# Attention rebuilt: two heads per 128 partitions, q and k as f16 high and low parts that stay on chip

**Profiler page.** One profiled execution on the slowest core, in us unless ns is written; L12 is line 12 of the kernel. 1 busy time (PEld: TensorE's weight loads), 2 busy tenths in 40 slices (PEclk: granted clock), 3 DMA queues, 4 the chain that ended last, 5 costly groups with the idle time before them and its releaser, 6 DMA issues. The chain is left out here.

```text
span 1579.7 us, 32733 instructions
## 1 busy us (share of the span) xinstructions
PE 1201.6 (76%) x11892; PEld 831.8 (53%) x11892; DVE 1161.8 (74%) x2338; ACT 671.2 (42%) x1532; POOL 566.8 (36%) x759
## 2 busy tenths in 40 slices
PE   2786659999998765538999993888888328999991
PEld 1453424444443533327988881444444228888881
DVE  7656766777772578777888774999899576788774
ACT  1452115666667365525555551111111124565550
POOL 6313410000000266413444442565657412544440
PEclk9997889999999887859999996999999658999996
DMA  4001840343300144312111113101110011111115
GB/s 148 1 1 40 132 109 10 52 56 47 42 2 1 58 134 137 104 54 65 47 40 45 41 41 117 41 27 37 31 34 14 16 59 47 44 43 43 43 41 170
DMA packets 63555, 87.58 MB, mean 55 GB/s; under 512 B 10658, under 2 KB 43490, under 8 KB 63330
## 3 DMA queue, kind: packets, MB, share of 16 engines
q1 hardware_dynamic: 53794, 63.77, 16.2%
q0 software_dynamic: 7488, 20.46, 4.1%
q10 hardware_dynamic: 2176, 2.10, 0.4%
HBM read 63.29 MB, written 22.81 MB: 55 GB/s over the span
## 5 line engine op out<-in xcount | busy, mean ns | idle before, releaser
L1432 ACT ACTIVATE ex_gelu<-ps,ex_biases 128x128 f32<-128x128 f32 x624 | 178.4, 369 | 202.5 <-PE ps L1389 202.5
L838 DVE TENSOR_REDUCE at_max_pieces<-ps 128x1 f32<-128x512 f32 (+3 forms) x384 | 189.9, 550 | 65.6 <-PE ps L686 50.3
L1389 PE MATMUL ps<-ex_gelu_parts,ex_weights 128*128 128x128 f16 x3744 | 223.2, 220 | 0.0
L820 ACT ACTIVATE expert_weights<-ps 128x512 f32<-128x512 f32 (+3 forms) x384 | 173.1, 491 | 114.1 <-PE ps L699 75.6
L1389 PEld LDWEIGHTS ps<-ex_gelu_parts,ex_weights 128*128 128x128 f16 x3744 | 213.5, 98 | 0.0
L1467 DVE COPY ex_weights<-expert_weights 128x2048 f16 (+1 forms) x234 | 199.8, 881 | 0.7 <-issue 0.7
L1365 POOL DMA_INDIRECT moe_out<-ex_out,slot_outputs x78 | 88.9, 1140 | 238.1 <-DVE ex_out L1502 238.1
L1359 POOL DMA_INDIRECT ex_rows<-moe_rows,slot_tokens x78 | 129.9, 1665 | 96.7 <-POOLq L1054 59.7
L150 POOL TENSOR_TENSOR newton<-rstd 128x4 f32<-128x4 f32 x36 | 10.5, 293 | 385.9 <-DVE rstd L144 383.9
L683 PE MATMUL ps<-expert_weights 96*128 96x512 bf16 (+3 forms) x384 | 117.9, 337 | 23.3 <-DVE at_max_pieces L838 16.0
L1389 PE MATMUL ps<-ex_yT,ex_weights 128*128 128x128 f16 x1872 | 121.2, 223 | 15.9 <-DVE ex_yT L1477 15.5
(11 more groups left out here) (249 smaller groups left out, 2198.6 us busy)
## 6 DMA issues: line engine op xcount, KB each, us to landing
ew_raw<-in_L_ffn_W SPq DMA_DIRECT2D x32, 512.0 KB, 3.7
expert_weights<-qk_parts SPq DMA_DIRECT2D x96, 128.0 KB, 6.8
qk_parts<-pr_parts SPq DMA_DIRECT2D x16, 384.0 KB, 2.5
moe_rows<-rt_rows SPq DMA_DIRECT2D x8, 512.0 KB, 3.0
re_expert_rows<-moe_out SPq DMA_DIRECT2D x16, 256.0 KB, 2.7
re_rotation<-in_c_rotation SPq DMA_DIRECT2D x16, 256.0 KB, 2.6
co_rows<-moe_out SPq DMA_DIRECT2D x16, 256.0 KB, 4.8
w_natural<-in_L_ffn_w SPq DMA_DIRECT2D x2, 1024.0 KB, 7.8
```

The source lines that it names most:

```text
L820: nc.scalar.activation(E[:, (s * NU + u) % 2, hh, j * P:GW], ps[:, SB + n % NSB, j * P:GW], ACT.Exp, scale=HD ** -0.5).then_inc(ex.sem, 1)
L838: nc.vector.tensor_reduce(mx[:, s % 2, hh * BT + i, bk:bk + 1], ps[:, max_bank(c), 0:width(pieces[n])], AX.X, ALU.max).then_inc(mxd.sem, 1)
L1389: last = pe.matmul(bank[:, mo * P:(mo + 1) * P], w[:, pw, k, mo * P:(mo + 1) * P], act[:, pa, k, :], start=(k == 0 and n == 0), stop=(k == ...
L1432: last = nc.scalar.activation(g32[:, n, c, :], bank[:, c * P:(c + 1) * P], ACT.Gelu, bias=bb[:, par, n, c:c + 1], scale=scale)
```

**Old kernel.**

| what | us |
|---|---|
| median of the runs | 1579.6 |
| profiled execution, span from first to last instruction | 1579.7 |
| weight turning and first normalization (120 to 129) | 9 |
| projection stage (129 to 237) | 108 |
| attention steps (237 to 518) | 281 |
| TensorE busy, whole span | 1201.6 |
| VectorE busy, whole span | 1161.8 |
| ScalarE busy, whole span | 671.2 |

**Reference program.**

```python
def _L0_attn_ref(h, Wq, bq, Wk, bk, Wv, bv, Wo, bo):
    B, S, H = h.shape                      # 2, 1024, 256
    nh, hd = 16, 16
    q = (h @ Wq.T + bq).reshape(B, S, nh, hd)
    k = (h @ Wk.T + bk).reshape(B, S, nh, hd)
    v = (h @ Wv.T + bv).reshape(B, S, nh, hd)
    scores = jnp.einsum('bqhd,bkhd->bhqk', q, k) / jnp.sqrt(jnp.float32(hd))
    causal = jnp.tril(jnp.ones((S, S), dtype=bool))
    scores = jnp.where(causal, scores, jnp.finfo(scores.dtype).min)
    attn = jax.nn.softmax(scores, axis=-1)
    o = jnp.einsum('bhqk,bkhd->bqhd', attn, v).reshape(B, S, H)
    return o @ Wo.T + bo
...
x = x + _L0_attn_ref(_layernorm(x, axis=-1), ...)
```

**Change tried.** The separate weight-turning phase is gone: the weights are turned and split into f16 high and low parts at the start of the attention phase, and so is the normalized x. Each tile of 128 tokens gets q and k in one bank (three f16 products per half, and the bias as one more matmul), tokens on partitions. ScalarE writes the f16 high part into a packed tile of 64 columns a head, GpSimd a second copy of it and the low part; TensorE turns the packed tile, two heads per 128 partitions, and VectorE and ScalarE copy the result into QT and KT, which stay on chip. The store to memory and the loads are gone. The maximum takes two f16 rows instead of three bf16 ones. Scores and maximum pieces contract 64 rows, of which the two heads of a pair use separate halves; one exponential covers two heads in two banks. Pieces, turned outputs and turned maxima share a ring of three banks; the pieces of the next step are spread over a whole step's units.

```diff
-Q_PARTS = (0, 0, 0, 1, 1, 2)
-K_PARTS = (0, 1, 2, 0, 1, 0)
-QK = HD * len(Q_PARTS)
+HR = 4 * HD
+HALF = HR
+MAXROWS = 2
+KONE = 64.0
+PACKS = 3
...
-def transpose_weights_phase(nc, m, a, sig):
...
+def y_turns(slot):
+
+    return 1 + min(NG - 1, (slot + 1) // 4)
...
+def pack_turns(tile):
+
+    return y_turns(tile + 2) + tile + 1
...
+        RB, NR = 4, 3
+        OB = 7
...
+        CHAIN = 10
...
+            if s == 0 and u < CHAIN:
+                return [(1, n) for n in FIRST_SHARE[2 * u + half]]
+            if u < CHAIN:
+                return [(s + 1, n) for n in LATER_SHARE[2 * (u + NU - CHAIN) + half]] if s + 1 < STEPS else []
+            return [(s + 2, n) for n in LATER_SHARE[2 * (u - CHAIN) + half]] if s + 2 < STEPS else []
...
+            for t in range(NT):
+                g, i = divmod(t, GT)
+                pool.wait_ge(hi.sem, t + 1)
+                nc.gpsimd.tensor_copy(again_view(t), hi_view(t)).then_inc(split.sem, 1)
+                pool.wait_ge(evac.sem, t + 1)
+                nc.gpsimd.tensor_tensor(lo_view(t), full[:, t % 2, :].rearrange("p (w h d) -> p w h d", w=2, h=NH),
+                                        hi_view(t), ALU.subtract).then_inc(split.sem, 1)
...
             def max_piece(s, n):
...
-                last = pe.matmul(ps[:, max_bank(c), 0:w], Qp[0:QK, s % R, hh, i * P:(i + 1) * P],
-                                 Kp[0:QK, s % R, hh, bk * GW:bk * GW + w], start=True, stop=not diag)
+                bank = ring_bank()
+                last = pe.matmul(ps[:, bank, 0:w], QT[rows, b, pair, i * P:(i + 1) * P],
+                                 KT[rows, b, pair, bk * GW:bk * GW + w], start=True, stop=not diag)
...
+            def scores(s, u, pr):
                 G, kb = units[u]
+                b, gr = divmod(s, NH // HG)
                 j = max(0, kb - 4 * G)
+                n = (s * NU + u) * 2 + pr
+                if n >= 2:
+                    pe.wait_ge(ex.sem, n - 1)
+                for half in range(2):
+                    rows = slice(HALF * half, HALF * half + HALF)
+                    last = pe.matmul(ps[:, 2 * (n % 2) + half, j * P:GW], KT[rows, b, 2 * gr + pr, kb * P:(kb + 1) * P],
+                                     QT[rows, b, 2 * gr + pr, G * GW + j * P:(G + 1) * GW], start=True, stop=kb < 4 * G)
+                if kb >= 4 * G:
+                    for half in range(2):
+                        last = pe.matmul(ps[:, 2 * (n % 2) + half, j * P:(j + 1) * P], m.identb[:], m.mask16[:, 1, :],
+                                         start=False, stop=True)
                 last.then_inc(st.sem, 1)
...
+            def turn_packed(t):
+                n = pack_turns(t)
+                pe.wait_ge(split.sem, 2 * t + 2)
+                for w, bank, signal, copied in ((0, OB, back, bcopied), (1, 0, front, fcopied)):
+                    pe.wait_ge(copied.sem, n - 1)
+                    out = ps[:, bank, :].bitcast(F16)
+                    for pair in range(NH // 2):
+                        at = (w * NH // 2 + pair) * P
+                        last = pe.transpose(out[:, pair * P:(pair + 1) * P], packed[:, t % PACKS, at:at + P], m.ident16[:])
+                    last.then_inc(signal.sem, 1)
...
+            for t in range(NT + 2):
+                g, i = divmod(t, GT)
+                if t < NT:
...
+                    products = [(k, pw, py) for k in range(KD) for pw, py in ((0, 0), (1, 0), (0, 1))]
+                    for n, (k, pw, py) in enumerate(products):
+                        pe.matmul(ps[:, 1 + t % 2, :], yT[:, g % 2, py, k, i * P:(i + 1) * P], awp[:, pw, k, 0:2 * D],
+                                  start=(n == 0), stop=False)
+                    pe.matmul(ps[:, 1 + t % 2, :], m.pick[:], m.bparts[:, 0:2 * D], start=False, stop=True).then_inc(qkdone.sem, 1)
...
+                    if i == 3 and g + 1 < NG:
+                        turn_y(g + 1)
+                if t >= 2:
+                    turn_packed(t - 2)
+                for n in early(t):
...
+                    max_piece(0, n)
...
             for s in range(STEPS):
-                pe.wait_ge(mset.sem, 16 * PARTS * (s + 1))
+                pe.wait_ge(mset.sem, 16 * 2 * MAXROWS * (s + 1))
                 for u in range(NU):
...
+                    scores(s, u, 0)
+                    for step, n in share(s, u, 0):
+                        max_piece(step, n)
+                    scores(s, u, 1)
+                    if u >= 1:
+                        weigh(s, u - 1)
+                    elif s >= 1:
+                        weigh(s - 1, NU - 1)
+                    for step, n in share(s, u, 1):
+                        max_piece(step, n)
...
+                    for pr in range(2):
+                        n = (s * NU + u) * 2 + pr
                         act.wait_ge(st.sem, n + 1)
+                        nc.scalar.activation(E[:, (s * NU + u) % 2, 2 * pr:2 * pr + 2, j * P:GW],
+                                             ps[:, 2 * (n % 2):2 * (n % 2) + 2, j * P:GW], ACT.Exp, scale=HD ** -0.5).then_inc(ex.sem, 1)
```

More of the change, by code:

```diff
@@ L538, in ffn_phase, with y_turn_number @@
             s.phase_over(n)
-def transpose_weights_phase(nc, m, a, sig):
[L543 to L567, removed]
+def y_turns(slot):
+    return 1 + min(NG - 1, (slot + 1) // 4)
+def y_turn_number(g):
+    return 1 if g == 0 else y_turns(4 * g - 1) + 4 * g - 3
+def pack_turns(tile):
+    return y_turns(tile + 2) + tile + 1
 def attend_phase(nc, m, a, sig):
@@ L587, in attend_phase @@
[L587 to L592, removed]
+        m.awp = sb("attn_w_parts", [P, 2, KD, 3 * D], F16)
+        m.bhi = sb("attn_b_high", [P, 3 * D], F16)
@@ new lines, in attend_phase @@
+        m.bparts = sb("attn_b_parts", [P, 3 * D], F16)
+        m.pick = sb("attn_b_pick", [P, P], F16)
+        V, O, QT, KT, E, wn = m.over.V, m.over.O, m.over.QT, m.over.KT, m.over.E, m.over.wn
+        awp = m.awp
+        y = sb("pr_y", [P, GT, D], F32)
+        yp = sb("pr_y_parts", [P, 2, GT, D], F16)
+        yT = sb("pr_yT", [P, 2, 2, KD, GT * P], F16)
+        full = sb("pr_full", [P, 2, 2 * D], F32)
+        packed = sb("pr_packed", [P, PACKS, 2 * NH * HR + 2 * HR], F16)
+        loaded, wturned = sig("aw_loaded"), sig("aw_transposed")
@@ L603, in attend_phase @@
+        oT = full[:, 0, :]
         rec = sb("at_rec", [P, 4, HG], F32)
-        spread = [sig(f"at_qk_loaded{n}") for n in range(R)]
-        qk, mxd, mcd, mtd, mpr = sig("at_qk_done"), sig("at_max_done"), sig("at_max_ready"), sig("at_maxT_done"), sig("at_max_parts")
-        mset = sig("at_max_rows")
+        filled, freed, mcd, mset = sig("at_ring_filled"), sig("at_ring_freed"), sig("at_max_ready"), sig("at_max_rows")
         st, ex, pv = sig("at_st_done"), sig("at_exp_done"), sig("at_pv_done")
-        oev, otd, ord_, chain = sig("at_oT_ready"), sig("at_o_transposed"), sig("at_o_ready"), sig("at_chain")
+        oev, chain = sig("at_oT_ready"), sig("at_chain")
@@ new lines, in spread_over @@
+        def spread_over(first, last):
+            cost = [GW - max(0, kb - 4 * G) * P + 60 for G, kb in units]
+            slots = [(u % NU, half) for u in range(first, last) for half in range(2)]
+            weight = [cost[u] / 2 for u, _ in slots]
+            need = [width(p) + 90 for p in pieces]
+            out, n, passed, at = [], 0, 0, 0
+            for (u, half), w in zip(slots, weight):
+                at += w
+                some = []
+                while n < NP and passed < sum(need) * at / sum(weight) - 1e-6:
+                    some.append(n)
+                    passed += need[n]
+                    n += 1
+                out.append(some)
+            out[-1] += range(n, NP)
+            return out
@@ new lines, in attend_phase, with share @@
+        FIRST_SHARE = spread_over(0, CHAIN)
+        LATER_SHARE = spread_over(CHAIN - NU, CHAIN)
+        def share(s, u, half):
+            if s == 0 and u < CHAIN:
[3 more added lines that the diff above has]
+            return [(s + 2, n) for n in LATER_SHARE[2 * (u - CHAIN) + half]] if s + 2 < STEPS else []
+        passed, turn_at, rows_at, count = {}, [], [NP], NP + 1
@@ new lines, in attend_phase, with early @@
+        for s in range(STEPS):
+            for u in range(NU):
+                count += len(share(s, u, 0)) + len(share(s, u, 1))
+                passed[s, u] = count
+                if (u >= 1 and u - 1 in UL[:-1]) or (u == 0 and s >= 1):
+                    turn_at.append(count)
+                    count += 1
+                if u == CHAIN - 1 and s + 1 < STEPS:
+                    rows_at.append(count)
+                    count += 1
+        def early(slot):
+            at = 4 * (slot - 5)
+            return range(at, at + 4) if slot >= 5 and at < NP else ()
@@ new lines, in col, with hi_view, lo_view, again_view @@
+        def col(hh, i):
+            return (hh % 2) * 2 * BT + (hh // 2) * BT + i
+        def hi_view(t):
```

(154 more changed lines are left out.)

338 lines of the change are left out of this document (122 added, 216 removed).

**Predicted.** TensorE's order of work was taken to bound full steps, ScalarE and hand-overs the last. From 1579.6 us, 38.5 (seven steps), 9 (last step) and 10 (projection) came off: about 1522 us; predicted 1523, range 1497 to 1555.

**After the run.** The kernel now needs 3.7% more time.

The kernel became slower: 1637.3 us against 1579.3 us, a ratio of 1.0373 (95% interval 1.0342 to 1.0404). The profiled execution spans 1631.2 us against 1579.7 us, 51.5 us more, and all of that lies in the eight attention steps: from the first exponential to the end of the last they take 329.8 us (237.5 to 567.3), before 276.8 us (237.2 to 514.0). The projection stage ends where it ended.

What follows compares the result with a forecast made beforehand.

Steps and rivals of the forecast that it cites:

- two heads in two row halves overlap: Attention steps: paired 64-row score and maximum matmuls overlap as the value matmuls do, eight of which take 1.06 us together.
- the overlap takes a third off TensorE's step and hands the bound to VectorE, at 29.5 us a step: Seven attention steps with maxima: TensorE's step shrinks roughly a third, VectorE bounds; 29.5 us a step, 38.5 us less altogether.
- the forecast 5.5: Attention steps with maxima: 5.5 us less a step, seven times, 38.5 us.
- VectorE's work stays near 26 us a step: Attention steps: VectorE's reductions stay at 682 ns for 512 columns; about 26 of its 26.6 us remain.
- The last step was to fall from 36 to 27 us: Last attention step, without maxima: half as many exponentials and paired scores, 27 instead of 36 us.
- The 9 us: Last attention step: forecast gain of 9 us, from 36 to 27 us.
- The projection stage was to fall from 108 to 98 us at 5.5 us a tile: Projection stage before attention: about 5.5 us a tile gives 98 us instead of 108, 10 us less.
- The way to a slower end that was named: Projection and attention: tile chain fails to pipeline, 9 us a tile; halves do not overlap, steps near 35 us; slower: 0.06.
- its 1620 us: Whole kernel: forecast time if the tile chain does not pipeline and the row halves do not overlap.
- The price given for a failing overlap alone: Attention steps: if only the overlap of row halves fails, steps fall to about 32 us, kernel to about 1548 us.

Runs made afterwards that it cites:

- full rows: Whole change with row halves alone undone, every score and maximum matmul contracting all 128 partitions: 1569.6 us, ratio to before 0.9927.
- the changes alone: Kernel with 128-row scores and pieces, with mask matmuls contracting 64 rows instead of 128: 1656.7 us, ratio to before 1.0458.

**Why the prediction was wrong.**

The main cause: the causal masks, added by identity matmuls, have 128 rows and were left so, while the score matmuls and maximum pieces around them went to 64 rows. Every change between the two costs TensorE 0.10 us at full clock, there are 48 detours a step into a mask and out again (32 for pieces, 16 for score pairs), and a stream broken up in this way also loses TensorE's clock. Making the score and piece matmuls 128 rows again, and nothing else, took the kernel from 1637.3 to 1569.6 us with the clock at 1.00 in all steps but the first (0.97); keeping the row halves and giving the masks 64 rows too took it to 1555.3 us; taking 128-row scores and pieces and putting back only the changes, by 64-row masks, took it to 1656.7 us. These three kernels leave out part of the work (the first and third add up the scores of two heads, the second and third leave out half of each mask): they show where the time goes, and none can be used as it is.

Of the changes the Trainium skill says on its page "TensorEngine Tiling (Array Packing)", section Key Properties: "Changing tiling mode (not just tile) drains the TensorE". The traces agree: a mask's weights, loaded while the matmul before it ran, are loaded across a change only when the mask itself starts (both at 401.70 us in the kernel after; in the kernel before the load started 0.16 us ahead of the mask, together with the matmul in front). The price, 0.10 us each way, is the traces'.

Point by point:

- That two heads in two row halves overlap was right. Two score matmuls of 512 columns took 0.38 us together, as long as one.
- That the overlap takes a third off TensorE's step and hands the bound to VectorE, at 29.5 us a step, is the step that failed. It put the changes of row mode between the matmuls at nothing, and it had no term for the clock. The seven steps with maxima took 43.2 us on average (302.7 us from 237.5 to 540.2). From the runs, as an estimate: 35.4 us with full rows and no changes; with the changes alone 41.7 us at full clock (45.8 us at a clock of 0.90 and 49.5 at 0.81, carried on to 1.00), so about 6.3 us for the changes (48 full detours of 0.2 us would be 9.6; why not all count in full was not followed); the overlap gives back 4.3 of it, since the whole change takes 37.4 us at full clock; and 5.8 us come from the clock, which stood between 0.73 and 0.91 in six of the seven steps. The sum for the changes and the clock, 12 us a step, was not in the prediction. The gain was sized too high as well: with 64 rows in the masks too, a step at a clock of 1.00 still took 31.8 us with VectorE busy for 25.7 of it, so VectorE was not the bound there either, and a step gained 3.4 us on the 35.2 of before instead of the forecast 5.5.
- That VectorE's work stays near 26 us a step was nearly right: 26.9 to 29.3 us in the steps that do the full work, but in a step of 43 us it was waiting for TensorE.
- The last step was to fall from 36 to 27 us. It took 27.1 us, as forecast, at a clock of 0.81. But before it had taken 27.8 us, from its first exponential to its last; the window of 36 us had reached into the step before and the stage after. The 9 us were a gain on time that was not there.
- The projection stage was to fall from 108 to 98 us at 5.5 us a tile. The tile was sized well. The 16 tiles' first projections start between 140.4 and 221.9 us, some 5.4 us apart. But 16 tiles of 5.5 us are 88, which left 10 us of the 98 for the start and the end of the stage, and these took 21.6. The first tile starts 11.4 us into the stage, 5 us later than before (140.4 against 135.0), because the weights and the first normalized tokens are now turned and split in one chain ahead of it; and from the start of the last tile to the first exponential it is 15.6 us, 10.2 more than a tile, for the turns, the pieces of step 0 and the transfer of its maxima (TensorE waits 4.4 us for that). The stage took 108.5 us.
- The way to a slower end that was named, a tile chain that does not pipeline and halves that do not overlap, did not happen. That its 1620 us came near the measured time was chance. The price given for a failing overlap alone, steps of 32 us and 1548 us, was too low: with the row halves undone and nothing else the steps took 35.4 us and the kernel 1569.6 us.

The clock. In the kernel after, the steps had a mean granted clock of 0.73 to 0.91 apart from one at 1.00, so TensorE spent part of them at the lower of its two levels, 1.2 GHz; before, all but the first of them were at 1.00, 2.4 GHz. It was not the waits for other engines by themselves that did this: with 128-row scores and pieces TensorE waited 7.3 us for the turned maxima, as in the whole change, and kept the clock. With that wait alone filled the kernel took 1616.2 and 1626.0 us in two executions, with some steps at 1.00 and one at 0.75, and 1643.1 and 1644.4 us in two others, so what the wait adds stays open. The page "TensorE: Matmul & The Clock Gate" of the Trainium skill, in its section "A second HAM failure mode: psum-queue depth-cycling", describes, for a kernel that cycles through PSUM banks, the clock going to and fro when TensorE idles briefly but often between groups of matmuls. The pair of runs with 128-row scores (masks of 128 rows: clock 1.00; masks of 64 rows: 0.81 to 0.93) agrees that frequent short breaks can do it; here the breaks are changes of row mode. How many such breaks are too many was not measured: with 64-row masks on the row halves TensorE still changes mode for the value matmuls, and the clock in its full steps is 0.95 to 1.00. That run also shows that 64 rows as such are not what loses the clock.

Issuing the pieces in pairs, to change once for two masks, hardly helped (1631.8 us). It took away only 8 of the 32 detours of the pieces in a step, because half of the pairs of masks were split between two turns of the order, and TensorE's waits for free banks of the ring of three grew from 1.8 to 13.8 us over the seven steps. At equal clock a step became 1 us shorter. What taking away most of the pieces' changes would bring in a kernel that computes the same was not measured.

The rest of the change is a small gain. With the row halves out, the kernel stands at 0.9927 (0.9908 to 0.9946) of the kernel before: its steps take 35.4 us, about as before (35.2), its last one 24.5 instead of 27.8 us with exponentials of two heads at once, and its attention starts at 235.1 instead of 237.2 us. Its attention so ends 5.7 us earlier; the rest of the 10 us lies behind it and was not followed.

**What to carry to other kernels.**

Before packing two small contractions into row halves of TensorE, list every matmul that stands between them, masks and biases added by an identity included: each one with another number of rows cost 0.10 us here on the way in and on the way out, about half of the 0.22 us from one 512-column matmul to the next, and 48 of them a step cost the clock as well. The way out would be to give such matmuls the same rows as their neighbours, or to group them; no complete kernel here shows what that brings. And cut windows at the events of the work, not at round numbers, before a difference of a few microseconds is built on them.

**What the hardware showed.**

Two things had not been expected. A change of row mode costs the same 0.10 us whether a 64-row matmul stands between 128-row ones or the other way round, and it shows in no wait of a matmul: only in weight loads that no longer run ahead of their matmul, as idle time of the loads put down to "issue" (42.2 us ahead of the pieces' masks, 1.3 us before). And such breaks of a tenth of a microsecond, with the same hand-overs between the engines, are enough to bring its granted clock from 1.00 down to 0.81 to 0.93 in the full steps of otherwise equal kernels.
